# Causal mask in an attention stage: from a product on TensorE to a selection on GpSimd

**Trace summary.** One profiled execution on the slowest core, in us unless ns is written; L12 is line 12 of the kernel. 1 busy time (PEld: TensorE's weight loads), 2 busy tenths in 40 slices (PEclk: granted clock), 3 DMA queues, 4 the chain that ended last, 5 costly groups with the idle time before them and its releaser, 6 DMA issues. The chain is left out here.

```text
span 989.9 us, 12399 instructions
## 1 busy us (share of the span) xinstructions
PE 814.1 (82%) x4319; PEld 654.3 (66%) x4319; DVE 518.8 (52%) x928; ACT 252.5 (26%) x489; POOL 351.1 (35%) x294
## 2 busy tenths in 40 slices
PE   1685348888788258998499999999699999999998
PEld 0574237677676246776366766776588788888886
DVE  6644447686766455665866666660343522223333
ACT  2010000000000224342344444444234133322221
POOL 5002577777773042100533333310012143333432
PEclk9998578989899769999599999999599899999999
DMA  9213798888884300000100000000203001111002
GB/s 251 75 44 101 229 310 268 289 264 262 249 241 139 118 0 1 0 0 1 43 1 1 1 1 1 1 1 0 92 1 88 1 0 43 42 42 42 0 1 104
DMA packets 51181, 82.84 MB, mean 84 GB/s; under 512 B 21314, under 2 KB 25410, under 8 KB 51134
## 3 DMA queue, kind: packets, MB, share of 16 engines
q0 software_dynamic: 12512, 41.61, 13.8%
q1 hardware_dynamic: 30304, 28.61, 9.7%
q10 hardware_dynamic: 8318, 12.01, 3.5%
HBM read 70.33 MB, written 11.88 MB: 83 GB/s over the span
## 5 line engine op out<-in xcount | busy, mean ns | idle before, releaser
L149 POOL DMA_INDIRECT G<-source_table,sources x149 | 153.7, 1031 | 52.0 <-issue 51.7
L917 PE MATMUL psum<-G,onehot 128*128 128x260 f32 x628 | 159.1, 419 | 15.1 <-DVE G L835 15.1
L917 PEld LDWEIGHTS psum<-G,onehot 128*128 128x128 f32 x628 | 131.1, 211 | 39.0 <-DVE G L835 16.6
L1884 DVE SCALAR_TENSOR_TENSOR X<-psum,gates,X 128x512 f32<-128x512 f32 x80 | 60.1, 751 | 146.9 <-PE psum L1916 146.9
L1803 POOL TENSOR_TENSOR hid_lo<-hid,hid_hi 128x1024 fp32r<-128x1024 f32 (+1 forms) x24 | 48.3, 2029 | 136.1 <-ACT hid_hi L1836 136.1
L835 DVE TENSOR_TENSOR G<-G 128x512 f32<-128x512 f32 x149 | 93.6, 699 | 0.9 <-ACT G L868 0.9
L1491 PE MATMUL psum<-Qs,K_hi 128*128 128x256 f32 (+3 forms) x176 | 89.1, 508 | 2.4 <-ACT PT L1381 2.2
L1419 DVE TENSOR_REDUCE part_max<-psum 128x1 f32<-128x512 f32 (+1 forms) x112 | 60.8, 580 | 43.6 <-PE psum L1472 38.7
L1506 PE MATMUL psum<-w_stage,Vs 128*128 128x512 f32 (+1 forms) x192 | 74.0, 481 | 0.1
L1833 ACT ACTIVATE hid<-psum,b_col 128x512 f32<-128x512 f32 (+1 forms) x48 | 29.4, 614 | 148.6 <-PE psum L1903 135.3
L1494 PE MATMUL psum<-queries_maxima,K_lo 128*128 128x256 f32 (+3 forms) x176 | 61.2, 352 | 0.0
(11 more groups left out here) (263 smaller groups left out, 1647.7 us busy)
## 6 DMA issues: line engine op xcount, KB each, us to landing
w_stage<-in_L_ffn_W_dram SPq DMA_DIRECT2D x16, 512.0 KB, 4.8
targets_row<-target_table SPq DMA_DIRECT2D x12, 416.0 KB, 5.7
held<-sums ACTq DMA_DIRECT2D x13, 260.0 KB, 5.1
sums<-flush ACTq DMA_DIRECT2D x13, 260.0 KB, 3.8
sums<-zeros ACTq DMA_DIRECT2D x1, 2600.0 KB, 10.8
source_table<-row SPq DMA_DIRECT2D x10, 260.0 KB, 2.0
G<-source_table,sources POOLq DMA_INDIRECT x149, 4.5
out_dram<-X SPq DMA_DIRECT2D x4, 512.0 KB
```

The costliest lines, as they stand in the source:

```text
L149: nc.gpsimd.indirect_dma_start(G[0:ne, t, :], None, source_table, bass.IndirectOffsetOnAxis(ap=sources[0:ne, n:n + 1], axis=0)).then_inc(g ...
L917: last = nc.tensor.matmul(psN[b][i], onehot[o][0:ne, t, :], G[b][0:ne, t, i * HALF:(i + 1) * HALF], start=(t == 0), stop=(t == nt - 1))
L1884: nc.vector.scalar_tensor_tensor(X[:, t, :], psE[t % NO][:, :], gates[:, t, bass.ds(e, 1)], X[:, t, :], ALU.mult, ALU.add).then_inc(mixed, 1)
```

**Old kernel.**

- time, median of 3 runs: 992.76 us (991.91 to 993.36)
- profiled execution, its own time: 991.73 us
- its span: 989.9 us
- attention's products on TensorE: from about 484 to 692 us
- mask product L1493: 80 times, median busy time 230 ns
- 484 to 510 us: TensorE busy, granted clock: 21.78 of 26.00 us, 0.82
- 560 to 585 us: TensorE busy, granted clock: 24.68 of 25.00 us, 1.00
- 560 to 585 us: VectorE, ScalarE, GpSimd busy: 16.25, 12.04 and 8.54 us

**Reference program.**

```python
q = _l2norm(q) * scale * qn_g
k = _l2norm(k) * scale * kn_g
scores = jnp.einsum('bhqd,bhkd->bhqk', q, k) * dh ** (-0.5)
causal = jnp.tril(jnp.ones((n, n), bool))
scores = jnp.where(causal, scores, jnp.finfo(scores.dtype).min)
attn = jax.nn.softmax(scores, axis=-1)
o = jnp.einsum('bhqk,bhkd->bhqd', attn, v)
```

**Change tried.** The bf16 product that adds `mask_k` to the transposed scores of a diagonal block is gone. After the exponential, GpSimd sets the weights of later keys in the block to zero (`cut`), and the values product waits for that before it reads the first diagonal block of a slot. GpSimd now goes through the slots in order: before the cuts of a head's first slot it stages the next head's `Q` and `K_hi`, before those of the second slot its `QM` and `K_lo`, before those of the third its values. The first head's `K_lo` counts on `k_split` in place of a semaphore of its own.

```diff
-        mask_k = sb("mask_k", [P, P], BF16)
...
-        first_staged, first_split = sem("first_staged"), sem("first_split")
+        first_staged, diagonals_cut = sem("first_staged"), sem("diagonals_cut")
...
-                nc.gpsimd.memset(mask_k[:, :], 0.0)
...
-                                        base=0, pattern=[[-1, P]], channel_multiplier=1)
-                nc.gpsimd.affine_select(out=mask_k[:, :], in_=mask_k[:, :], compare_op=ALU.is_ge, fill=MASKED,
-                                        base=0, pattern=[[1, P]], channel_multiplier=-1).then_inc(masks_made, 1)
+                                        base=0, pattern=[[-1, P]], channel_multiplier=1).then_inc(masks_made, 1)
...
-                for h in range(1, H):
+                def cut(s):
+                    h, c = SLOTS[s]
+                    for kt in CHUNKS[c]:
+                        lo = (kt - CHUNKS[c][0]) * P
+                        pool.wait_ge(weighed, key_no(h, c, kt) + 1)
+                        block = PT[s % 2][kt][:, lo:lo + P]
+                        last = nc.gpsimd.affine_select(out=block, in_=block, compare_op=ALU.is_ge, fill=0.0,
+                                                       base=0, pattern=[[1, P]], channel_multiplier=-1)
+                    last.then_inc(diagonals_cut, 1)
+                    pool.wait_ge(diagonals_cut, s + 1)
+
+                def scores_of(h):
                     j, b = h // 2, h % 2
                     rows, others = halves(h)
-                    if h >= 2:
-                        pool.wait_ge(keyed, NK * (h - 1))
-                    pool.wait_ge(v_staged, h)
                     nc.gpsimd.tensor_copy(Q[b][rows, :], QT[rows, j, :]).then_inc(q_hi_staged, 1)
                     nc.gpsimd.tensor_copy(K_hi[b][rows, :], KT[rows, j, :]).then_inc(hi_staged, 1)
                     nc.gpsimd.tensor_copy(K_hi[b][others, :], KT[rows, j, :]).then_inc(hi_staged, 1)
                     pool.wait_ge(hi_staged, 2 * h)
-                    pool.wait_ge(others_cleared, 2 * b + 2)
+
+                def keys_of(h):
+                    j, b = h // 2, h % 2
+                    rows, others = halves(h)
                     nc.gpsimd.tensor_copy(QM[b][rows, :], QT[rows, j, :]).then_inc(q_staged, 1)
                     nc.gpsimd.tensor_tensor(K_lo[b][rows, :], KT[rows, j, :], K_hi[b][rows, :].bitcast(F32),
                                             ALU.subtract).then_inc(k_split, 1)
-                    pool.wait_ge(k_split, h)
-                    values_of(h)
+                    pool.wait_ge(k_split, h + 1)
+
+                pool.wait_ge(v_staged, 1)
+                for s, (h, c) in enumerate(SLOTS):
+                    if h + 1 < H and c == 0:
+                        if h >= 1:
+                            pool.wait_ge(keyed, NK * h)
+                        scores_of(h + 1)
+                    if h + 1 < H and c == 1:
+                        if h == 0:
+                            pool.wait_ge(others_cleared, 4)
+                        keys_of(h + 1)
+                    if h + 1 < H and c == 2:
+                        values_of(h + 1)
+                        pool.wait_ge(v_staged, h + 2)
+                    cut(s)
...
-                    if kt >= first:
-                        nc.tensor.matmul(out[:, lo:lo + P], ident_b[:, :], mask_k[:, :], start=False, stop=False)
...
+                    if kt == first:
+                        pe.wait_ge(diagonals_cut, s + 1)
+                    if kt == 0:
                         if s >= 2:
                             pe.wait_ge(o_read, s - 1)
```

More of the change, by code:

```diff
@@ L1440, in _ @@
                 nc.vector.tensor_tensor(K_lo[0][rows, :], KT[rows, 0, :], K_hi[0][rows, :].bitcast(F32),
-                                        ALU.subtract).then_inc(first_split, 1)
+                                        ALU.subtract).then_inc(k_split, 1)
                 maxima(*SLOTS[0])
@@ L1520, in _ @@
                             pe.wait_ge(first_staged, 4)
-                            pe.wait_ge(first_split, 1)
                         else:
                             pe.wait_ge(q_staged, h)
-                            pe.wait_ge(k_split, h)
+                        pe.wait_ge(k_split, h + 1)
                     pe.wait_ge(max_ready, s + 1)
```

**Predicted.** TensorE was taken to bound the attention stage; removing 72 mask products at 0.13 us saves 9.4 us, with no new wait, so 992.8 - 9.4 gives about 983.5 us, range 980.5 to 987.5 us.

**After the run.** The kernel now needs 0.62% less time.

| | before | after |
|---|---|---|
| time, median | 992.62 us (991.91 to 993.36) | 986.23 us (984.85 to 986.69) |
| ratio, 95% interval | | 0.9938 (0.9920 to 0.9956) |
| span of the profiled execution | 989.9 us | 984.8 us |
| first to last keys product on TensorE | 485.76 to 686.42: 200.65 us | 486.46 to 682.02: 195.56 us |
| from the first keys of a head to those of the next, head 0 | 27.78 us | 28.74 us |

The changed kernel is 6.4 us faster by the medians. The two profiled stretches from the first to the last keys product differ by 5.10 us, and that is the part that belongs to attention's pipeline; the stages on both sides aren't touched and shift by a microsecond or two from one execution to the next (in the eight profiled executions of this study attention's first instruction lies between 469.9 and 473.9 us).

What follows compares the result with a forecast made beforehand.

Steps and rivals of the forecast that it cites:

- The bound and the sign: Attention stage: TensorE busy 24.68 of 25.00 us, eighty GpSimd selections fit beside it; chances 0.89 faster, 0.06 within 0.2%, 0.05 slower.
- 0.3 to 0.6 us estimated: One 128x128 selection on GpSimd in float32, estimated from 0.29 us measured in bf16.
- The size of the gain: Mask products removed from TensorE at diagonal blocks: nine a head, 72 x 0.13 = 9.4 us saved.
- The last place of the second slot: Last diagonal block of the middle slot: probably saves nothing, since the next keys wait for a ScalarE exponential.
- The price: One mask product on TensorE costs about 0.13 us, from neighbours starting 0.36 us apart with it, 0.23 us without.
- a little more: First head of attention: saves slightly more than the other heads because the clock is low; no size given.
- No new wait on the path: All heads: GpSimd finishes staging casts and cuts in time, even in a head's first slot, so TensorE gets no new wait.
- The strongest rival named: Casts or selections slow beside VectorE; first-slot cuts late, TensorE stands 2.2 us a head, 17.6 us, about 1001 us; slower: 0.05.
- within a microsecond: First slot of a head: GpSimd cuts the last block within a microsecond of the slot's last exponential.

**Why the prediction was right, and where it was too high.**

The kernel went from 992.62 to 986.23 us, ratio 0.9938 (0.9920 to 0.9956): faster, as forecast, and inside the range given (980.5 to 987.5 us), but 2.7 us over the likeliest time, 983.5 us.

**Main cause.** From 510 to 660 us TensorE is busy for 24.6 to 24.7 of every 25 us, in both kernels, and eighty small mask products were taken out of its stream. With that removal alone, and the weights of later keys in the diagonal blocks left in, the stretch from attention's first to its last keys product fell from 200.65 to 193.89 us, 6.76 us, and the kernel took 985.86 us against 992.34 us. Putting the product back into the changed kernel, cuts and all, brought back 200.79 us and 992.39 us. So the whole gain is the product on TensorE.

**The bound and the sign: right.** The forecast was that TensorE's order of work sets the time there and that the eighty selections on GpSimd fit beside it. One selection took 0.29 us, just under the 0.3 to 0.6 us estimated, and every head but the first takes 24.32 to 24.33 us with the cuts and without them.

**The size of the gain: 9.4 us forecast, 6.76 us there.** The sum was 72 products at 0.13 us: nine of the ten in each head, priced by one pair of 512 columns. Two parts of it were off.

First, two places a head are free, not one. The last place of the second slot was named rightly: the next keys wait for an exponential there. The other is the second of the first slot. A score product a little later writes a bank of PSUM, the memory that TensorE's products go to, out of which VectorE must first have taken the maxima. Timeline of the kernel before, then of the changed one:

```profile
565.03 1.29 DVE L1419 TENSOR_REDUCE part_max<-psum 128x1 f32<-128x512 f32 x2 [2.33 <-PE psum L1472]
...
565.78 0.50 PE L1472 MATMUL psum<-K_hi,Qs 128*128 128x512 f32 x1
```

```profile
564.82 1.29 DVE L1440 TENSOR_REDUCE part_max<-psum 128x1 f32<-128x512 f32 x2 [2.01 <-PE psum L1493]
...
565.57 0.49 PE L1493 MATMUL psum<-K_hi,Qs 128*128 128x512 f32 x1
```

In both, the score product starts 0.75 us behind the start of the two reductions (565.03 to 565.78; 564.82 to 565.57), which take 1.29 us together: by an estimate, half of that, the first of them has just ended. What is saved on TensorE between the scores that this reduction reads and that place is waited away. No wait of TensorE is listed there; the product ahead, whose end is modelled, fills the time. That both places are free was shown: with the mask product back at these two alone, sixteen in all, the stretch was 195.54 us, against 195.56 us.

Second, the other eight save 0.11 us on average and not 0.13. The price came from one pair of keys products with a mask product between them, 0.36 us apart, and another pair without, 0.23 us apart. That the price was near is partly luck, since the pairs differ in more than the mask product: once it was gone, the first pair was still 0.32 us apart, and the rest of the gain came at the products behind it. The steps between keys products of the two traces differ by 0.11 to 0.13 us at six places and by 0.08 us at the two where a slot ends in a block of 128 columns. Together that is 0.88 us a head, for 1.17 forecast. Nor did the first head give a little more, as forecast for its low clock: with the removal alone it went from 27.78 to 27.00 us, 0.78 us.

**No new wait on the path: wrong in the first head.** It cost 1.67 of the 6.76 us, which leaves the 5.10 us by which the stretch got shorter. The forecast watched the cuts, and looked for the danger in every head. The harm came from the reordered staging, and once: in the first head GpSimd's subtraction for the second head's `K_lo` moved from before to beside VectorE's staging of the second head's `Q`. It started at 497.46 us, VectorE's at 497.54 us; VectorE then took 4.20 us, for 1.90 us before the change and 1.49 us in the heads after, and TensorE stood for 1.50 us. With that subtraction moved two slots later the staging took 1.49 us, the wait was gone, and the stretch was 194.62 us, 0.94 us less than with the change alone. With the product kept and only the cuts and the new order added, the two engines met in the other order, GpSimd's subtraction took the delay, and the stretch was 200.79 us against 200.65 us. With the subtraction moved ahead of the cuts instead, the cuts came late, TensorE waited 1.63 us for them, and the stretch was 197.34 us.

**The strongest rival named** was that casts or selections run much longer beside VectorE's work on the same memory, so that late cuts cost 2.2 us in each of eight heads. In heads 1 to 6 one cut does take 1.23 us for 0.29, beside VectorE's staging. It ends 1.29 us behind the last exponential of its slot, where the forecast said within a microsecond, and still 0.7 us before it is needed. So the mechanism was real, and its price in those heads was nil.

**What stays open.** The 1.67 us of the first head are a difference between profiled executions: two of the changed kernel, which agree to 0.01 us, and one of the kernel with the product out and no cuts. The median times of the two kernels, 986.23 and 985.96 us against 985.86 us, don't show it. The mean granted clock differed from run to run (0.906 to 0.914 in the eleven runs of the changed kernel, 0.908 in both profiled ones), so how often the first head goes as profiled is not shown. The last 0.73 us between 194.62 and 193.89 us goes with the clock, which rose from half (1.2 GHz) to full for the rest of the stage 12.4 us behind the first keys in the one kernel and 10.7 us in the other. That the clock's later rise is why those steps are longer is read from the traces, in which the same two steps between keys products took 2.56 us with the clock full from 10.7 us, 3.41 us from 12.4 us and 4.13 us from 14.1 us; what put it later wasn't tried. And the medians give a gain of 6.4 us where the profiled stretches give 5.1 us; a second set of runs gave 0.9943 (0.9922 to 0.9963), and 5.1 us is a ratio of 0.9949, inside both intervals, so no more is made of the difference.

**What to carry to other kernels.**

Price an instruction in a full pipeline by how far apart its neighbours start, at each kind of place where it stands, and then look a few instructions on for a wait that would swallow the gain: here two of ten places were free. When work is handed to another engine and its order is changed for it, follow the first pass of the loop by itself, since start-up work shifts what runs beside what; a steady state that is clean in seven heads says nothing of the first. When two engines can block one another, put the long operation where its partner has nothing urgent, rather than trust to who comes first by 0.02 us.

**What the runs showed of the hardware.**

- GpSimd and VectorE operations that both read the core's memory didn't share it here: the later of the two waited for the earlier one to end. The subtraction for `K_lo` on GpSimd ran from 497.46 to 500.39 us; VectorE's, begun at 497.54 us, ended at 501.74 us, 1.35 us behind it, and takes 1.42 to 1.49 us where no GpSimd operation is ahead of it. With the order turned round it was GpSimd's that grew, from 2.93 to 4.16 us. The Trainium skill's page "SBUF — State Buffer", section "Who interferes with whom", says that a VectorE instruction with two inputs in SBUF contends with a GpSimd one that reads SBUF, and that issue order decides which of them blocks; both traces agree.
- The order was decided by 0.01 to 0.02 us between the starts of VectorE's small subtraction and GpSimd's cast. It came out the same way in both profiles of the changed kernel and with the mask product put back at two places a head, but the other way with it put back at all ten.
- In the first head TensorE's granted clock took its steps between half and full at different places: before the change it was full from 0.8 to 4.2 us behind the first keys and again from 11.0 us, with the change only from 10.8 us, and with two mask products a head put back from 3.8 to 7.3 us and again from 14.1 us. In that last kernel the later rise cost nothing: the ninth keys product came 1.63 us later than in the changed kernel, the tenth at the same time (16.10 and 16.14 us behind the first), because VectorE's delayed staging ended 15.3 us behind the first keys in both.
